# Block rounding in layer 2 of a four-layer network: the constant made on ScalarE, the next pair gated in between, the down results added by halves

### What does this kernel compute?

```python
BLOCK = 16
_GRID = jnp.array([0.0, 0.5, 1.0, 1.5, 2.0, 3.0, 4.0, 6.0], dtype=jnp.float32)
_MID = jnp.array([0.25, 0.75, 1.25, 1.75, 2.5, 3.5, 5.0], dtype=jnp.float32)

def fp4_quant_dequant(x):
    xb = x.reshape(shape[:-1] + (shape[-1] // BLOCK, BLOCK))
    scale = jnp.max(jnp.abs(xb), axis=-1, keepdims=True) / 6.0
    scale = jnp.maximum(scale, jnp.float32(1e-12))
    xn = xb / scale
    idx = jnp.searchsorted(_MID, jnp.abs(xn))
    q = _GRID[idx] * jnp.sign(xn) * scale
    return q.reshape(shape)
...
H, I = (128, 352)
```

### What does the change do?

Before, VectorE made the rounding constant of each value in two instructions (exponent bits masked out, then scaled with a floor) and added and subtracted it. Now ScalarE makes |x| * MAGIC in one activation (`Abs`), and VectorE takes the maximum with 1.5 * MAGIC inside the add and inside the subtract, two instructions of the form scalar_tensor_tensor. While ScalarE works, VectorE gates the next pair and finds its scales (steps 0 to 2), which go to a second buffer for scales. The down results of four batches now share one PSUM bank and are added in one 512-column instruction per half of the stream, the first half beside the last pair's rounding. ScalarE runs one small Silu ahead of the stage. The order of TensorE's work, and the number of its `keep_clock` matmuls, change with it. Rounding of weights and of the stage's input is left as it was.

```diff
+MAGIC = 2.0 ** 22 - 4.0
...
-        QA = ATT[:, 0:T]
-        QC = ATT[:, 1024:2048]
+        QA = ATT[:, 0:2 * I2]
+        QC = ATT[:, 2 * I2:4 * I2]
...
+        QSP = [QS, ATT[:, 3840:3968].rearrange("p (i b) -> p i b", i=2)]
...  ScalarE
+            s.activation(HG[:, 0:1], RSTD[:, 0:1], ACT.Silu)
             turned(5, halves=(0,))
...
+            def sizes(p):
+                act.wait_ge(unit_ready, p + 1)
+                s.activation(QC, QA, ACT.Abs, scale=MAGIC).then_inc(size_ready, 1)
+
+            def quantised_out(t):
+                m = 3 * S * (t % 2)
+                act.wait_ge(f2_t, t + 1)
+                copy(HQT[:, m:m + 2 * S], PS[4 + t % 2][:, 0:2 * S])
+                copy(HQT[0:I2 - 256, m + 2 * S:m + 3 * S], PS[4 + t % 2][0:I2 - 256, 2 * S:3 * S]).then_inc(f2_tc, 1)
+
             silu(0)
             turned(5, halves=(1,))
-            for p in range(B // 2):
+            silu(1)
+            sizes(0)
+            for p in range(1, B // 2):
                 if p + 1 < B // 2:
                     silu(p + 1)
-                for t in (2 * p, 2 * p + 1):
-                    (wait for f2_t, two copies to HQT)
+                quantised_out(2 * p - 2)
+                sizes(p)
+                quantised_out(2 * p - 1)
+            quantised_out(B - 2)
+            quantised_out(B - 1)
...  VectorE
-            def down_added(p):
-
-                dve.wait_ge(f2_down, 2 * p + 2)
-                for t in (2 * p, 2 * p + 1):
-                    v.scalar_tensor_tensor(X[:, t, :], PS[6 + t % 2][:, 0:D], tg(6), X[:, t, :],
-                                           ALU.mult, ALU.add).then_inc(f2_added, 1)
-                dve.wait_ge(f2_added, 2 * p + 2)
+            def half_added(h):
+
+                dve.wait_ge(f2_down, TH * (h + 1))
+                v.scalar_tensor_tensor(stream(h), PS[6 + h][:, :], tg(6), stream(h), ALU.mult, ALU.add).then_inc(f2_added, 1)
+                dve.wait_ge(f2_added, h + 1)
-            for p in range(B // 2):
+            def gated_pair(p):
+
                 for t in (2 * p, 2 * p + 1):
                     (wait for f2_silu, multiply gate and up)
                 dve.wait_ge(f2_used, 2 * p + 2)
-                quantise(QD[:, 0:2 * I2], 2 * I2)
+                for k in range(3):
+                    quantise_step(k, QD[:, 0:2 * I2], 2 * I2, QS=QSP[p % 2])
+
+            def units(p):
+                ...
+                v.scalar_tensor_tensor(blk(QA), blk(QD[:, 0:2 * I2]), 1.0 - 2.0 ** -23, per,
+                                       ALU.mult, ALU.mult).then_inc(unit_ready, 1)
+                dve.wait_ge(unit_ready, p + 1)
+
+            def rounded(p):
+                ...
+                dve.wait_ge(size_ready, p + 1)
+                now(v.scalar_tensor_tensor(QA, QC, 1.5 * MAGIC, QA, ALU.max, ALU.add))
+                now(v.scalar_tensor_tensor(QA, QC, 1.5 * MAGIC, QA, ALU.max, ALU.subtract))
                 if p >= 1:
-                    down_added(p - 1)
                     dve.wait_ge(f2_t, 2 * p)
-                scaled_back(HQ, 2 * I2).then_inc(f2_q, 1)
+                v.scalar_tensor_tensor(blk(HQ), blk(QA), -1.0, scale, ALU.mult, ALU.mult).then_inc(f2_q, 1)
                 dve.wait_ge(f2_q, p + 1)
 
+            gated_pair(0)
+            for p in range(B // 2):
+                units(p)
+                if p + 1 < B // 2:
+                    gated_pair(p + 1)
+                else:
+                    half_added(0)
+                rounded(p)
+
             stats(7, 0, X)
-            down_added(B // 2 - 1)
+            half_added(1)
             stats(7, 1, X)
...  TensorE
-            up2(0)
-            turn(5, *quantised, halves=(1,))
-            for p in range(B // 2):
-                if p + 1 < B // 2:
-                    up2(p + 1)
-                if p == 0:
-                    pe.wait_ge(xt_ready, 12)
-                keep_clock((12, 12, 14, 18)[p])
-                (transposes of pair p, then its down products)
+            up2(0)
+            turn(5, *quantised, halves=(1,))
+            up2(1)
+            pe.wait_ge(xt_ready, 12)
+            keep_clock(10)
+            up2(2)
+            keep_clock(6)
+            quantised_turned(0)
+            up2(3)
+            down2(0)
+            keep_clock(9)
+            for p in range(1, B // 2):
+                quantised_turned(p)
+                down2(p)
+                keep_clock((0, 12, 8, 0)[p])
             keep_clock(16)
-            pe.wait_ge(f2_added, B)
+            pe.wait_ge(f2_added, 2)
```

More of the change, by code:

```diff
@@ L505, in program @@
         act_high = sem("act_high")
+        unit_ready, size_ready = sem("unit_ready"), sem("size_ready")
         ring_full, act_freed, dve_freed = sem("ring_full"), sem("act_freed"), sem("dve_freed")
@@ L1351, in attention, with quantise_step @@
                 settle()
-            def quantise_step(k, src, n, parts=128, scratch=None):
+            def quantise_step(k, src, n, parts=128, scratch=None, QS=QS):
                 nb = n // QB
@@ L1490, in _ @@
                 dve.wait_ge(f2_used, 2 * p + 2)
-                quantise(QD[:, 0:2 * I2], 2 * I2)
+                for k in range(3):
+                    quantise_step(k, QD[:, 0:2 * I2], 2 * I2, QS=QSP[p % 2])
+            def units(p):
+                blk = lambda x: x.rearrange("p (b k) -> p b k", k=QB)
+                nb = 2 * I2 // QB
+                per = QSP[p % 2][:, 1, 0:nb].rearrange("p (b o) -> p b o", o=1).to_broadcast([128, nb, QB])
+                v.scalar_tensor_tensor(blk(QA), blk(QD[:, 0:2 * I2]), 1.0 - 2.0 ** -23, per,
+                                       ALU.mult, ALU.mult).then_inc(unit_ready, 1)
+                dve.wait_ge(unit_ready, p + 1)
+            def rounded(p):
+                blk = lambda x: x.rearrange("p (b k) -> p b k", k=QB)
+                nb = 2 * I2 // QB
+                scale = QSP[p % 2][:, 0, 0:nb].rearrange("p (b o) -> p b o", o=1).to_broadcast([128, nb, QB])
+                dve.wait_ge(size_ready, p + 1)
+                now(v.scalar_tensor_tensor(QA, QC, 1.5 * MAGIC, QA, ALU.max, ALU.add))
+                now(v.scalar_tensor_tensor(QA, QC, 1.5 * MAGIC, QA, ALU.max, ALU.subtract))
                 if p >= 1:
-                    down_added(p - 1)
                     dve.wait_ge(f2_t, 2 * p)
-                scaled_back(HQ, 2 * I2).then_inc(f2_q, 1)
+                v.scalar_tensor_tensor(blk(HQ), blk(QA), -1.0, scale, ALU.mult, ALU.mult).then_inc(f2_q, 1)
                 dve.wait_ge(f2_q, p + 1)
+            gated_pair(0)
[6 more added lines that the diff above has]
+                rounded(p)
             stats(7, 0, X)
-            down_added(B // 2 - 1)
+            half_added(1)
             stats(7, 1, X)
@@ L1960, in up2, with quantised_turned @@
                     mm(PS[m + 1][:, 0:I2], XT[:, t * S:(t + 1) * S], W2Q[:, I2:2 * I2]).then_inc(f2_up, 1)
-            up2(0)
-            turn(5, *quantised, halves=(1,))
-            for p in range(B // 2):
-                if p + 1 < B // 2:
-                    up2(p + 1)
-                if p == 0:
-                    pe.wait_ge(xt_ready, 12)
-                keep_clock((12, 12, 14, 18)[p])
+            def quantised_turned(p):
                 pe.wait_ge(f2_q, p + 1)
@@ L1976, in _, with down2 @@
                     last.then_inc(f2_t, 1)
+            def down2(p):
                 for t in (2 * p, 2 * p + 1):
@@ L1981, in _ @@
                         at = 3 * S * (t % 2) + c * S
-                        last = mm(PS[6 + t % 2][:, 0:D], HQT[0:k, at:at + S], W2Q[0:k, 2 * I2 + c * D:2 * I2 + (c + 1) * D], c == 0, c == 2)
+                        last = mm(PS[6 + t // TH][:, (t % TH) * D:(t % TH + 1) * D], HQT[0:k, at:at + S],
+                                  W2Q[0:k, 2 * I2 + c * D:2 * I2 + (c + 1) * D], c == 0, c == 2)
                     last.then_inc(f2_down, 1)
+            up2(0)
[13 more added lines that the diff above has]
+                keep_clock((0, 12, 8, 0)[p])
             keep_clock(16)
-            pe.wait_ge(f2_added, B)
+            pe.wait_ge(f2_added, 2)
             turn(6, *normed(7, XN))
```

### What does the profiler show before the change?

How to read it: one execution, slowest core, us unless ns; L and a number is a source line. 1 busy time by engine, 2 the same in 40 slices (tenths; PEclk the granted TensorE clock), 3 DMA queues, 4 the chain that set the end, 5 groups by cost and what they waited for, 6 DMA issues and landing times.

```text
span 707.3 us, 10271 instructions
## 1 busy us (share of the span) xinstructions
PE 654.1 (92%) x3617; PEld 473.5 (67%) x3617; DVE 469.8 (66%) x1093; ACT 440.2 (62%) x822; POOL 179.1 (25%) x215
## 2 busy tenths in 40 slices
PE   5989999998998999998999999998889997979997
PEld 2679996565666766776677667764545665757775
DVE  2586675587668475388567783469966753767775
ACT  5566554877468647684377476735237664968873
POOL 4333001530232241233423412140022001223421
PEclk9999999999999999999999999999999998999999
DMA  5120002020002000202020200010002000210001
GB/s 141 54 84 11 1 1 76 1 91 1 1 15 75 15 31 1 75 0 90 16 75 16 75 2 1 0 48 1 1 1 60 2 1 1 55 35 0 1 1 30
DMA packets 27361, 20.98 MB, mean 30 GB/s; under 512 B 5409, under 2 KB 22571, under 8 KB 27311
## 3 DMA queue, kind: packets, MB, share of 16 engines
q1 hardware_dynamic: 26591, 20.29, 9.7%
q10 hardware_dynamic: 720, 0.04, 0.1%
HBM read 19.80 MB, written 0.52 MB: 29 GB/s over the span
## 4 chain that ended last, share of the span: by engine, by line
PE 62%; ACT 16%; DVE 15%; issue 4%; POOL 2%; DMA 1%; SPq 0%; DVEq 0%; ACTq 0%; POOLq 0%
PE PS L1516 54%; ACT PS L862 5%; PE PS L1767 3%; ACT H2h L860 3%; ACT H1h L860 2%; PE PS L1631 2%; ACT XN L770 1%; ACT WH L754 1%; PE PS L1789 1%; PE PS L1684 1%; DVE ST L1036 1%; DVE H2l L1219 1%; ACT ATT L754 1%; DVE QS L1361 1%; POOL RSTD L656 1%
## 5 line engine op out<-in xcount | busy, mean ns | idle before, releaser
L664 POOL TENSOR_TENSOR WL<-RAW,WH 128x512 fp32r<-128x512 f32 (+2 forms) x76 | 86.4, 1151 | 138.2 <-ACT WH L754 137.9
L1219 DVE TENSOR_TENSOR H2l<-PS,H2h 128x512 fp32r<-128x512 f32 x104 | 70.6, 689 | 64.5 <-ACT PS L862 63.3
L1219 DVE TENSOR_TENSOR H1l<-PS,H1h 128x512 fp32r<-128x512 f32 x80 | 54.6, 689 | 36.0 <-ACT PS L862 35.3
L754 ACT ACTIVATE ATT<-PS 77x512 f32<-77x512 f32 (+5 forms) x92 | 46.7, 533 | 34.2 <-PE PS L1974 17.4
L656 POOL TENSOR_TENSOR RSTD<-VE,MHALF 128x4 f32<-128x4 f32 x18 | 19.1, 1059 | 182.5 <-DVE VE L1046 146.8
L1516 PE MATMUL PS<-H1h,WH 128*128 128x512 f32 x146 | 60.2, 412 | 2.2 <-DVE H1l L1219 2.2
L682 POOL TENSOR_TENSOR XT<-XT,YW 128x512 f32<-128x512 f32 x24 | 31.0, 1292 | 118.0 <-DVE YW L1156 118.0
L1516 PE MATMUL PS<-MB,identb 128*128 128x512 bf16 (+1 forms) x246 | 60.2, 369 | 0.0
L1516 PE MATMUL PS<-XTh,WH 128*128 128x512 f32 x128 | 53.5, 418 | 7.0 <-DVE XTl L1064 4.1
L1516 PE MATMUL PS<-H1l,WH 128*128 128x512 f32 x146 | 57.2, 392 | 0.0
L1516 PE MATMUL PS<-H1h,WL 128*128 128x512 f32 x146 | 57.1, 391 | 0.0
(11 more groups left out here) (252 smaller groups left out, 1604.6 us busy)
## 6 DMA issues: line engine op xcount, KB each, us to landing
RAW<-in_L_ffn_spec_W SPq DMA_DIRECT2D x4, 1024.0 KB, 5.5
RAW<-in_L_ffn_w SPq DMA_DIRECT2D x16, 256.0 KB, 3.1
RAW<-in_L_ffn_up_W SPq DMA_DIRECT2D x8, 256.0 KB, 2.7
RAW<-in_L_ffn_down_W SPq DMA_DIRECT2D x8, 256.0 KB, 3.1
RAW<-in_L_ffn_spec1a_W SPq DMA_DIRECT2D x2, 512.0 KB, 4.5
RAW<-in_L_ffn_spec1b_W SPq DMA_DIRECT2D x2, 512.0 KB, 6.1
RAW<-in_L_ffn_wg SPq DMA_DIRECT2D x4, 176.0 KB, 2.6
RAW<-in_L_ffn_wu SPq DMA_DIRECT2D x4, 176.0 KB, 2.7
```

The lines of the kernel that those rows point to most:

```text
L664: g.tensor_tensor(lo, RAW[0:r["rows"], r["raw"] + s["c0"]:r["raw"] + s["c1"]], hi.bitcast(fp32), ALU.subtract).then_inc(lo_done, 1)
L754: return s.activation(o, i, ACT.Copy)
L1219: v.tensor_tensor(lo, full, hi.bitcast(fp32), ALU.subtract).then_inc(split_done, 1)
```

### How long did it take before?

| what | value |
|---|---|
| time, median of 3 runs | 709.12 us (709.09 to 709.57) |
| profiled execution: its time / span in the profile | 709.06 us / 707.3 us |
| mean granted clock of TensorE | 0.982 of full speed |
| busy over the span: TensorE, VectorE, ScalarE, GpSimd | 92%, 66%, 62%, 25% |
| the stage, 495 to 505 us: busy TensorE, VectorE, ScalarE | 7.69, 9.55, 1.91 us of 10 |
| the stage, 505 to 515 us: busy TensorE, VectorE, ScalarE | 9.39, 9.55, 2.90 us of 10 |

### Did it help?

Change in run time: -0.46%.

The changed kernel took 706.9 us (median of 5 runs, 705.49 to 707.78), beside 709.12 us before (5 runs, 708.40 to 710.29). The two medians lie 2.2 us apart. The ratio on record is 0.9954, with a 95% interval of 0.9935 to 0.9973 (the means of these ten runs give 0.9964, inside it): at 709.12 us that is 3.3 us faster, between 1.9 and 4.6. The profiled execution took 707.52 us, its span is 705.8 us and its mean granted clock 0.976.

The account below looks back on a forecast made before the run. The prediction took VectorE's queue to bound the stage, at 8.06 us per pair. Gains of 4.5 us (constant) and 1.1 us (adds), less 1.0 us of waits, made 4.6 us off 709.1: 704.5 us, range 703.2 to 706.4.

Parts of the forecast that it names:

- VectorE sets the pace: In the stage VectorE repeats every 8.06 us per pair without idle time; what leaves its queue leaves the path.
- 4.5 us for the constant: On VectorE, two instructions of about 0.56 us each go from every pair: 4 x 1.12 = 4.5 us gained.
- 1.1 us net for the adds: On VectorE, paired adds worth 1.95 us fall out; a 512-column add (0.7 us) and about 0.1 us at the end come in.
- 1.0 us for the new waits: At the last pair, 0.8 us charged for Abs on ScalarE queued behind copies, and 0.2 us for the last transposes.
- The late starts of transposes forecast for some pairs: On TensorE, dummy matmuls of 0.226 us each stand ahead of transposes; only the last pair has too little VectorE work as cover.
- the silent one: Unstated assumption that the stage's whole net gain, 4.6 us, reaches the time; no term for anything outside the stage.
- The tail, from the last rounded pair to the norm, stays as it is: At the end of the stage, from the last rounded pair to the norm, no change in time was counted.
- The rival, a table load for each change between Abs and Silu: On ScalarE, up to eight loads of 1.28 us, 10.2 us, giving 714.7 us; called unlikely, with 0.04 for any slower outcome.

### Why was the prediction right, and the steps of it that missed?

**The main cause of the measured outcome.** The stage, from the first gate product to the start of the last down add, got 5.2 us shorter (34.57 to 29.38 us), because VectorE, which had no idle time in it up to the last down result, has less to do: 6.30 us per middle pair instead of 8.06. Over the stage, the two instructions for the constant go from four pairs (4 x 1.12 = 4.5 us) and the paired adds from three (3 x 0.65 = 1.95 us); one large add costs 0.8 us (0.75 and the gap ahead of it) and a wait for ScalarE 0.44, which makes 5.2. The larger part is the constant moved to ScalarE: with it put back alone the stage was 33.44 us, 4.1 us longer, and no gain in time was left (0.9995 of the kernel before, interval 0.9974 to 1.0015). With the adds by pairs put back alone the stage was 31.32 us, 1.9 us longer, but the time (0.9951, interval 0.9926 to 0.9976) can't be told from that of the change. The two add to more than 5.2 because with paired adds two waits grow: that for the last Abs to 1.04 us, and one of 0.26 us for a down result. The new order and the small Silu by themselves show no saving: with the constant put back the stage was still 1.1 us shorter than before (34.57 to 33.44 us), which is what the adds account for.

**VectorE sets the pace (right).** The prediction took VectorE's queue for the path of the stage, as long as the other engines keep up. Putting the constant back cost 4.06 us, the 4.5 us of its instructions less the 0.44 us of the wait that it did away with: nothing of it was hidden.

**4.5 us for the constant, 1.1 us net for the adds (right).** Leaving the two instructions out of the old kernel took 4.5 us off VectorE's path to the statistics behind the last rounding (31.65 to 27.17 us). The 512-column add took 0.75 us where 0.7 was estimated, and the last one 0.14 us more than the two adds it replaces, where 0.1 was; with the 1.95 us that fall out that is 1.06 us net. The new add and subtract took 0.89 us each, like the old ones, as assumed.

**1.0 us for the new waits (too much).** The prediction charged 0.8 us for VectorE's wait for the last Abs and 0.2 us for the last transposes. This step mis-sized a term: the wait for the last Abs was 0.44 us, and the last transposes cost next to nothing. From the end of the last scaling back to the down add it is 519.55 - 516.56 = 2.99 us, where it was 2.95. That is most of why the stage won 5.2 us and not 4.6. The late starts of transposes forecast for some pairs were there but harmless: the second pair was rounded at 505.37 us and its transposes began at 506.37 us, behind dummy matmuls, while VectorE had the next pair's work.

**The time of 704.5 us, range 703.2 to 706.4 (median of the first measurement above both).** The failed step is the silent one, that all that leaves the stage leaves the time. The prediction said "The tail, from the last rounded pair to the norm, stays as it is", which held but for the 0.14 us of the last add, and gave no term to anything outside the stage. In the first profile of the change 0.78 us were lost ahead of the stage, before the first instruction that the change adds, and the part behind it took 186.25 us instead of 183.34, so 2.9 more of the 5.2 us were gone. The granted clock of the stretch from 616 to 632 us was 0.68 instead of 0.89, and TensorE stood 10.2 us at half clock there instead of 3.4. That loss isn't a cost that the change always makes: run again, the change had the stage at 29.35 us, the part behind it at 183.1 us, the clock of that stretch at 0.89, and a ratio of 0.9927 (0.9901 to 0.9953), 5.2 us at 709.1. Its span was still only 3.4 us shorter than the old kernel's, as the part ahead took 2.1 us longer. The first measurement's ratio, 0.9954 (0.9935 to 0.9973), is 3.3 us. The two intervals overlap, so the two measurements don't contradict each other. By both ratios together the change is worth between 3.3 and 5.2 us, and the 4.6 predicted lies between. That it does is in part luck: 0.6 us too little for the stage stand against losses outside it that the sum had no term for. The direction was right.

How the 2.9 us behind the stage divide is only read from one pair of traces, not isolated. Against the kernel before, ScalarE's instructions came 4.45 us early right behind the stage, 4.26 from 527.6 us of the old kernel's span on, 3.98 ahead of the routing (the choice of experts in layer 3), 2.78 at the routing's Exp (602.26 beside 605.04 us) and 1.48 from 632.3 us to the end. The first step is, by its size, mostly the longer last add. The second and the last lie where TensorE stood at half clock in the changed kernel (to 597.0 us, and from 617.5 to 627.7 us). The step of 1.2 us at the routing is in part a wait of 0.71 us for TensorE's products, which the old kernel did not have, and in part a VectorE instruction of 64 columns that took 1.25 us instead of 0.69.

**The rival, a table load for each change between Abs and Silu (rightly held unlikely).** The changed kernel has one load of 1.28 us, at 484.15 us, ahead of the stage, and none until the attention's Exp at 528.11 us. The Trainium skill, "ScalarE: Activation LUTs", section "Table sets: the hidden batching unit", states that cheap functions, abs among them, appear in every table set; the trace agrees for the set loaded there, as none of the four Abs among the eight Silu brought a load.

### What carries over to other kernels?

Where one engine has no idle time in a stage and its neighbours fill their waits with dummies, price a change by what leaves that engine's queue, and look at which wait ends last at the final step. Work given to an engine that was mostly idle (ScalarE, 1.9 of 10 us busy in part of this stage) cost here only the wait of the last item, 0.44 us, which had too little to hide behind. When dummy matmuls fill a wait that the change shortens, their number has to shrink with it: with the two instructions for the constant merely left out of the old kernel, 18 dummies held the last transposes back by 1.2 us, and the stage shrank by 3.4 us where VectorE saved 4.5. A gain of half a per cent in one stage can be missing from the span of a profile because executions differ elsewhere (here by 2.9 us behind the stage in one profile of the change and 0.8 and 2.1 us ahead of it in two), so compare the length of the stage inside the profile first, then the parts ahead of it and behind it, and read the clock by stretch before looking for a cost of the change.

### What did the runs show that was not expected?

The place and length of the half-clock stretches changed between executions of the same program. The change's two profiles had 10.2 us and 3.4 us of half clock at about the same point of layer 3. A stretch of 6.8 to 6.9 us ahead of it, from 592.4 us before and from 590.2 us after, stood in all six profiles without added dummies. Sixteen dummy matmuls in a 4 us gap of TensorE held the clock in that gap, in both kernels. In the kernel before, it fell 8 us after their end for 3.4 us, six more dummies held real work back by 1.5 us, and the time did not move (1.0008, interval 0.9989 to 1.0028). What decides the place was not settled.

An instruction of VectorE on 64 columns (the routing's subtraction) took 0.69 us in the kernel before and 1.25 us after, where its neighbours on 64 columns took 0.22 to 0.23. GpSimd was making the low part of the weights at the time, in two instructions of 1.3 us each (from 603.64 us before, from 599.62 us after). In both profiles the subtraction ended 0.1 us behind the GpSimd instruction in which it had begun (605.01 beside 604.93 us, and 602.23 beside 602.14), and in the second profile of the change, where it began 0.1 us ahead of that end, it took 0.22 us. So its length reads as a wait for GpSimd's instruction to end, set by where in it the subtraction happens to start. No run took GpSimd's work away from there.
